# Softmax scores of a Perceiver block: one 2048-column maximum per head, the lower query part by TensorE and ScalarE, four reciprocals at once

## The diff under test

Scores are taken by VectorE in one pass of 2048 columns, so TensorE starts the scores of a head only after the whole pass of the head before, and VectorE its pass only after all 12 matmuls. The lower part of the queries is left in PSUM by a matmul with minus the identity on the upper part, and copied out by ScalarE in the next slot. Reciprocals of four heads are one instruction.

```diff
-    FIRST: {0: "v", 2: "v", 4: "v", 5: "a", 7: "a", 8: "v", 9: "a", 11: "a", 12: "v", 13: "a", 15: "a"},
+    FIRST: {0: "a", 2: "v", 4: "a", 5: "a", 7: "a", 8: "a", 9: "a", 11: "a", 12: "a", 13: "a", 15: "a"},
...
# TensorE
+            if not (kind == FIRST and j == 0):
+                pe.wait_ge(taken, at(s, NH, j))
             for h in range(2):
-                if not (kind == FIRST and j == 0):
-
-                    pe.wait_ge(taken, at(s, 2 * NH, 2 * j - 1 + h))
-
                 for q_part, c_part, c in ((0, 0, 0), (0, 1, 0), (0, 0, 1), (0, 1, 1), (1, 0, 0), (1, 0, 1)):
...
-                mm.then_inc(scored, 1)
+            mm.then_inc(scored, 1)
...
+        def lower_queries(s, j):
+
+            n = at(s, 4, 1 + sorted(QUERY_SLOTS).index(j))
+            group = QUERY_SLOTS.index(j)
+            pe.wait_ge(upper_ready, n)
+            if n == 1:
+                pe.wait_ge(minus_ready, 1)
+            pe.matmul(ps_m[:, :], minus[:, :], q_t[:, 0, 4 * group:4 * group + 4, :].rearrange("p n f -> p (n f)"),
+                      start=False, stop=True, skip_group_check=True).then_inc(lower_left, 1)
...
                     scores(kind, s, j)
+                    if j - 1 in QUERY_SLOTS and j - 1 in SMALL[kind]:
+                        lower_queries(s, j - 1)
                     if kind != LAST and 4 * j in BY_TENSOR:
                         add_unit(kind, s, 4 * j)
...
# ScalarE
+        def lower_of(s, j):
+
+            group = QUERY_SLOTS.index(j)
+            act.wait_ge(lower_left, at(s, 4, 1 + sorted(QUERY_SLOTS).index(j)))
+            act.activation(q_t[:, 1, 4 * group:4 * group + 4, :],
+                           ps_m[:, :].rearrange("p (n f) -> p n f", n=4), ACT.Copy).then_inc(small_out_a, 1)
...
                     for m in (4 * j + 2, 4 * j + 3):
                         unit_of(kind, s, par, m)
+                if j - 1 in SMALL[kind] and j - 1 in QUERY_SLOTS:
+                    lower_of(s, j - 1)
...
# VectorE
-                if pair:
+                if pair and j % 4 == 1:
 
                     p = (j - 5) // 2 % 8
-                    dve.wait_ge(exp_ready, at(s, NH, j - 3))
-                    dve.reciprocal(rsum[:, 2 * p:2 * p + 2], sums[:, 2 * p:2 * p + 2]).then_inc(rsum_ready, 1)
+                    dve.wait_ge(exp_ready, at(s, NH, j - 1))
+                    dve.reciprocal(rsum[:, 2 * p:2 * p + 4], sums[:, 2 * p:2 * p + 4]).then_inc(rsum_ready, 1)
...
-                        dve.memset(pace[:, h:h + 1], 0.0)
-                        lo, hi = h * (T // 2), (h + 1) * (T // 2)
-                        dve.tensor_tensor_reduce(probs[:, j % 2, lo:hi], ps_s[:, lo:hi], bias[:, par, lo:hi], -1.0 / Q_UP, HIGH,
-                                                 ALU.add, ALU.min, tops[:, h:h + 1]).then_inc(taken, 1)
-                    dve.wait_ge(taken, at(s, 2 * NH, 2 * j + 2))
-                    dve.tensor_scalar(negmax[:, j % 2:j % 2 + 1], tops[:, 0:1], tops[:, 1:2], PROB_UP,
-                                      ALU.min, ALU.add).then_inc(max_ready, 1)
...
+                    dve.memset(pace[:, 0:1], 0.0)
+                    dve.tensor_tensor_reduce(probs[:, j % 2, :], ps_s[:, :], bias[:, par, :], -1.0 / Q_UP, HIGH,
+                                             ALU.add, ALU.min, tops[:, 0:1]).then_inc(taken, 1)
+                    dve.wait_ge(taken, at(s, NH, j + 1))
+                    dve.tensor_scalar(negmax[:, j % 2:j % 2 + 1], tops[:, 0:1], PROB_UP, None, ALU.add).then_inc(max_ready, 1)
...
-                if SMALL[kind].get(j) == "v" and j in QUERY_SLOTS:
-                    group = QUERY_SLOTS.index(j)
-                    heads = slice(4 * group, 4 * group + 4)
-
-                    dve.wait_ge(upper_ready, at(s, 4, 1 + sorted(QUERY_SLOTS).index(j)))
-                    dve.tensor_tensor(q_t[:, 1, heads, :], ps_m[:, :].rearrange("p (n f) -> p n f", n=4),
-                                      q_t[:, 0, heads, :], ALU.subtract).then_inc(small_out_v, 1)
```

More of the change, by code:

```diff
@@ L40 @@
 SMALL = {
-    FIRST: {0: "v", 2: "v", 4: "v", 5: "a", 7: "a", 8: "v", 9: "a", 11: "a", 12: "v", 13: "a", 15: "a"},
-    MID: {0: "v", 1: "v", 2: "v", 3: "v", 4: "v", 5: "a", 6: "v", 7: "a", 8: "v", 9: "a", 10: "a",
-          11: "a", 12: "v", 13: "a", 14: "v", 15: "a"},
-    LAST: {0: "v", 1: "v", 3: "v", 5: "a", 6: "v", 7: "a", 9: "a", 10: "a", 11: "a", 13: "a", 14: "v",
+    FIRST: {0: "a", 2: "v", 4: "a", 5: "a", 7: "a", 8: "a", 9: "a", 11: "a", 12: "a", 13: "a", 15: "a"},
+    MID: {0: "a", 1: "v", 2: "v", 3: "v", 4: "a", 5: "a", 6: "v", 7: "a", 8: "a", 9: "a", 10: "a",
+          11: "a", 12: "a", 13: "a", 14: "v", 15: "a"},
+    LAST: {0: "a", 1: "v", 3: "v", 5: "a", 6: "v", 7: "a", 9: "a", 10: "a", 11: "a", 13: "a", 14: "v",
            15: "a", 17: "v", 19: "v", 20: "v", 21: "a", 22: "v"},
@@ L150, in cross_attention @@
     bf2 = sbuf(mem, "bf2", [1, 128])
-    tops = sbuf(mem, "tops", [128, 2])
+    tops = sbuf(mem, "tops", [128, 1])
     negmax = sbuf(mem, "negmax", [128, 2])
@@ L160, in cross_attention @@
     diag = sbuf(mem, "diag", [128, NDIAG, 128])
+    minus = sbuf(mem, "minus", [128, 128], F16)
     ps_s = psum(mem, "ps_s", [128, T])
@@ L181, in cross_attention @@
     small_out_a, small_out_v = sem("small_out_a"), sem("small_out_v")
-    upper_ready = sem("upper_ready")
+    upper_ready, lower_left, minus_ready = sem("upper_ready"), sem("lower_left"), sem("minus_ready")
     rsum_ready, y_added, base_ready = sem("rsum_ready"), sem("y_added"), sem("base_ready")
@@ L294, in body @@
                 if j == 0 and kind == FIRST:
+                    pool.tensor_scalar(minus[:, :], ident[:, :], -1.0, None, ALU.mult).then_inc(minus_ready, 1)
                     root(0, 1)
@@ L334, in scores @@
             if j == 12:
-                pe.wait_ge(small_out_v, small_count(kind, s, 0, "v"))
+                pe.wait_ge(small_out_a, small_count(kind, s, 0, "a"))
             elif j % 4 == 0 and kind != FIRST:
-                pe.wait_ge(small_out_v, small_count(FIRST if s == 1 else MID, s - 1, j + 4, "v"))
+                pe.wait_ge(small_out_a, small_count(FIRST if s == 1 else MID, s - 1, j + 4, "a"))
             bcol = (s % B) * T
+            if not (kind == FIRST and j == 0):
+                pe.wait_ge(taken, at(s, NH, j))
             for h in range(2):
-                if not (kind == FIRST and j == 0):
-                    pe.wait_ge(taken, at(s, 2 * NH, 2 * j - 1 + h))
                 for q_part, c_part, c in ((0, 0, 0), (0, 1, 0), (0, 0, 1), (0, 1, 1), (1, 0, 0), (1, 0, 1)):
@@ L408, in queries @@
                 mm = pe.matmul(ps_m[:, i * 128:(i + 1) * 128], w_score[:, 4 * group + i, :], x_t[:, :],
-                               start=True, stop=True)
+                               start=i == 0, stop=True, skip_group_check=True)
             mm.then_inc(small, 1)
+        def lower_queries(s, j):
[6 more added lines that the diff above has]
+                      start=False, stop=True, skip_group_check=True).then_inc(lower_left, 1)
         def small_product(kind, s, j):
@@ L475, in scaled_pair @@
             act.wait_ge(small, small_count(kind, s, j))
-            act.wait_ge(rsum_ready, at(s, 8, p + 1))
+            act.wait_ge(rsum_ready, at(s, 4, p // 2 + 1))
             if p == 0 and kind != FIRST:
@@ L580, in add_head @@
                     dve.wait_ge(small_out_v, small_count(kind, s, j - 2, "v"))
-                dve.wait_ge(rsum_ready, at(s, 8, (j - 5) // 2 + 1))
+                dve.wait_ge(rsum_ready, at(s, 4, (j - 5) // 4 + 1))
             else:
@@ L617, in body @@
-                    dve.wait_ge(taken, at(s, 2 * NH, 2 * j + 2))
-                    dve.tensor_scalar(negmax[:, j % 2:j % 2 + 1], tops[:, 0:1], tops[:, 1:2], PROB_UP,
-                                      ALU.min, ALU.add).then_inc(max_ready, 1)
+                    if not (kind == FIRST and j < 2):
+                        dve.wait_ge(lower_part, at(s, NH, j - 1))
+                    dve.wait_ge(scored, at(s, NH, j + 1))
+                    if not (kind == FIRST and j == 0):
+                        dve.wait_ge(max_ready, at(s, NH, j))
@@ new lines, in body @@
+                    if j == 0 and kind != FIRST:
+                        dve.wait_ge(bias_added, at(s, UNITS, 0))
+                    dve.memset(pace[:, 0:1], 0.0)
[3 more added lines that the diff above has]
+                    dve.tensor_scalar(negmax[:, j % 2:j % 2 + 1], tops[:, 0:1], PROB_UP, None, ALU.add).then_inc(max_ready, 1)
```

## The computation

```python
def attention(x, src, dist, bias, Wq, Wk, Wv, Wo, Wth, bth, Wto, bto):   # x: 4x128x128, src: 4x2048x128
    q = jnp.einsum('bfd,dnh->bfnh', x, Wq) * H ** (-0.5)                 # N = 16 heads, H = 64
    k = jnp.einsum('btd,dnh->btnh', src, Wk)
    v = jnp.einsum('btd,dnh->btnh', src, Wv)
    hbias = jax.nn.relu(dist[..., None] @ Wth + bth)                     # K = 32 hidden units for each (query, key)
    qs_bias = (hbias @ Wto + bto)[..., 0]
    logits = jnp.einsum('btnh,bfnh->bnft', k, q) + bias + qs_bias[:, None]
    w = jax.nn.softmax(logits, axis=-1)
    out = jnp.einsum('bnft,btnh->bfnh', w, v)
    return jnp.einsum('bfnh,nhd->bfd', out, Wo)

for i in range(4):
    x = x + attention(norm(x), src, dist, bias, ...)
    x = x + jax.nn.relu(norm(x) @ Wf1[i] + bf1[i]) @ Wf2[i] + bf2[i]
```

## Where the time went without the edit

| | |
|---|---|
| median time | 2358.31 us |
| time of the profiled execution | 2356.86 us |
| its span | 2355.1 us |
| TensorE matmuls busy | 2006.6 us (85%) |
| VectorE busy | 2029.1 us (86%) |
| ScalarE busy | 1910.3 us (81%) |
| GpSimd busy | 1723.4 us (73%) |
| mean granted TensorE clock | 0.944 of full |

### Its profile

One profiled execution on the slowest core, in us unless ns is written; L12 is line 12 of the kernel. 1 busy time (PEld: TensorE's weight loads), 2 busy tenths in 40 slices (PEclk: granted clock), 3 DMA queues, 4 the chain that ended last, 5 costly groups with the idle time before them and its releaser, 6 DMA issues. The chain is left out here.

```text
span 2355.1 us, 34587 instructions
## 1 busy us (share of the span) xinstructions
PE 2006.6 (85%) x12337; PEld 1338.8 (57%) x12337; DVE 2029.1 (86%) x3335; ACT 1910.3 (81%) x2201; POOL 1723.4 (73%) x725
## 2 busy tenths in 40 slices
PE   3768988898988888898889898889889888988779
PEld 3735555555655555565555555555555555655666
DVE  6989999999999999999999999999999999952442
ACT  5878989898989898898989898989889898833153
POOL 3337879787878888787978787888878797898100
PEclk8679999999999999999999999999999999998789
DMA  6648888878888888888888887888788877787300
GB/s 221 233 124 165 161 155 159 154 153 179 155 163 173 159 170 154 166 165 164 157 170 153 171 153 147 171 168 169 153 181 154 174 136 152 135 154 142 81 1 6
DMA packets 1100895, 359.04 MB, mean 152 GB/s; under 512 B 1075310, under 2 KB 1087284, under 8 KB 1092404
## 3 DMA queue, kind: packets, MB, share of 16 engines
q1 hardware_dynamic: 1096316, 356.61, 75.2%
q10 hardware_dynamic: 4408, 0.22, 0.1%
HBM read 75.47 MB, written 12.85 MB: 38 GB/s over the span
## 5 line engine op out<-in xcount | busy, mean ns | idle before, releaser
L469 ACT ACTIVATE unit<-side,gw_all 128x1024 f32<-128x1024 f32 x960 | 1139.2, 1234 | 11.3 <-DVE ps_g L568 2.9
L269 POOL TENSOR_TENSOR part<-probs,part 128x2048 f16<-128x2048 f32 x256 | 1046.5, 4088 | 20.5
L568 DVE SCALAR_TENSOR_TENSOR ps_g<-unit,gw_all,ps_g 128x1024 f32<-128x1024 f32 x780 | 1002.1, 1285 | 67.8 <-PE ps_g L386 18.2
L372 PE MATMUL ps_u<-probs_t,ctx_h 128*128 128x256 f16 x6144 | 778.0, 279 | 23.0 <-DMA probs_t<-part 23.0
L372 PEld LDWEIGHTS ps_u<-probs_t,ctx_h 128*128 128x128 f16 x6144 | 614.3, 100 | 220.0 <-issue 114.1
L265 POOL CAST part<-probs 128x2048 f16<-128x2048 f32 x256 | 483.9, 1890 | 331.0 <-ACT probs L499 330.9
L499 ACT ACTIVATE probs<-probs,negmax 128x2048 f32<-128x2048 f32 x256 | 512.4, 2002 | 259.2 <-DVE negmax L618 259.1
L347 PE MATMUL ps_s<-ctx_t,q_t 128*128 128x512 f16 x3072 | 706.2, 380 | 2.9 <-DVE tops L615 2.9
L615 DVE CUSTOM_DVE_ANT_0 probs<-ps_s,bias 128x1024 f32<-128x1024 f32 x512 | 608.5, 1220 | 16.0 <-PE ps_s L347 9.6
L347 PEld LDWEIGHTS ps_s<-ctx_t,q_t 128*128 128x128 f16 x3072 | 301.1, 98 | 314.4 <-DVE tops L615 3.9
L386 PE MATMUL ps_g<-unit,diag 128*128 128x512 f32 x480 | 272.3, 696 | 227.0 <-DVE ps_g L568 219.3
(11 more groups left out here) (196 smaller groups left out, 1319.7 us busy)
## 6 DMA issues: line engine op xcount, KB each, us to landing
side<-in_fside_BxSxS SPq DMA_DIRECT2D x16, 1024.0 KB, 6.8
mask<-in_mask_Bx1x1xS_ff SPq DMA_DIRECT2D x16, 1024.0 KB, 6.3
ctx_h<-ctx_parts SPq DMA_DIRECT2D x15, 1024.0 KB, 6.2
probs_t<-part SPq DMA_TRANSPOSE x512, 4.3
ctx_parts<-ctx_h SPq DMA_DIRECT2D x4, 1024.0 KB, 6.5
score_weights<-w_score SPq DMA_DIRECT2D x4, 1024.0 KB, 4.3
value_weights<-w_value SPq DMA_DIRECT2D x4, 1024.0 KB, 4.8
w<-in_L_ffn_w SPq DMA_DIRECT2D x16, 256.0 KB
```

Of the source, the lines that this page charges most:

```text
L269: pool.tensor_tensor(part[:, j % 2, 1, :], probs[:, j % 2, :], part[:, j % 2, 0, :], ALU.subtract).then_inc(lower_part, 1)
L372: mm = pe.matmul(ps_u[:, 0:256], ctx_h[:, own, c_part, k, :], probs_t[:, par, p_part, k, :, :].rearrange("p h f -> p (h f)"), start=k == 0 ...
L469: act.activation(unit[:, m % 4, :], side[:, lo:lo + T // 2], ACT.Relu, scale=gw(to, k), bias=gw(to, K + k)).then_inc(unit_ready, 1)
L568: dve.scalar_tensor_tensor(out=bias[:, 1 - par, lo:hi] if k == K - 1 else ps_g[:, :], in0=unit[:, m % 4, :], scalar=gw(s + 1, 2 * K + k), ...
```

## A guess before measuring

VectorE looked like the limit, but in even heads the pass would wait for TensorE's scores. Per pair plus about 0.8 minus 0.15 us, 120 x 0.65 = +78 us, somewhat more for slow units: 2442 us, range 2370 to 2500.

## Timing with the edit

New time over old: 1.0196, so slower.

The changed kernel takes 2405.4 us (2401.35 to 2408.94, 4 runs) against 2361.09 us for the kernel before in the same comparison: a ratio of 1.0196, interval 1.018 to 1.0213. It is slower by 44 us.

What follows compares the result with a forecast made beforehand.

Steps and rivals of the forecast that it cites:

- The later even pass: VectorE's pass in even heads must wait for all of TensorE's scores: plus about 0.8 us a pair of heads.
- The saving in the pass itself: One VectorE pass over the scores in place of two of 1.22 us: minus 0.15 us a pair.
- what stands behind the even pass: Rest of the pair up to TensorE's next unit: given no term of its own in the sum for a 16.21 us pair.
- Stretches of TensorE at the lower clock: TensorE's slow units (3.34 us rather than 1.96) after an idle stretch: as frequent or more so, adding somewhat to 78 us.
- off the path: VectorE's subtraction of 0.68 us every fourth head, just before the odd pass: TensorE's unit has already started, so no gain.
- VectorE's savings count: Rival: even scores come earlier, lateness under 0.2 us, VectorE's savings count partly: about 2320 us; chance of faster 0.14.
- the work taken off VectorE: About 0.3 us a head from the single pass, plus the 0.68 us subtraction every fourth head: near 110 us over 256 heads.

## Afterwards

### Why the prediction was right, and what it mis-sized

The forecast was slower, 2442 us with a range of 2370 to 2500. Measured was 2405.4 us against 2361.1. A pair, below, is an odd head and the even one after it, from one of TensorE's units of the bias to the next.

**The main cause: the scores of every even head come too late for a pass that needs all of them.** In each odd head TensorE adds one unit of the next bias, and can start it only when VectorE has added the unit before, just ahead of its odd pass (in 103 of 119 pairs this add was what ended TensorE's wait; in 16 it was ScalarE's making of the unit). The unit, the mixing and the 12 score matmuls of the even head then take TensorE 7.6 us at full clock. VectorE, with its odd pass and three units, is ready sooner: in the mean it stood idle 1.18 us ahead of the even pass, against 0.14 in the kernel before. With two passes of 1024 columns it could start on the first half of the scores; with one of 2048 it waits. Its idle time for scores rose from 43.5 to 179.9 us, while its work fell by 94.5 us. Splitting the passes again in the changed kernel gave 2325.4 us, so the one pass costs 80 us; having one pass in the even heads alone kept the whole loss (2412.5 us).

**The later even pass** was put at 0.8 us a pair, from two pairs. Measured over 115 pairs it starts 8.22 us after TensorE's unit rather than 7.47, 0.75 us later. Right.

**The saving in the pass itself** was put at 0.15 us a pair; from the pass's start to the next add it went from 2.56 to 2.42 us. Right.

**The step that was mis-sized: what stands behind the even pass.** The sum took this as unchanged, and so gave 0.65 us a pair, 78 us in all; measured were 0.38 us and 44 us. The forecast came out on the right side with a loss nearly twice the measured one. Missed was the unit that starts each half of the bias, twice a step, in an even head. It is the one whose both inputs lie in SBUF (the others read ps_g in PSUM). Group lines of the kernel before and of the changed one:

```profile
L568 DVE SCALAR_TENSOR_TENSOR ps_g<-unit,gw_all,mask 128x1024 f32<-128x1024 f32 x30 | 70.4, 2345 | 0.2 <-issue 0.2
```

```profile
L589 DVE SCALAR_TENSOR_TENSOR ps_g<-unit,gw_all,mask 128x1024 f32<-128x1024 f32 x30 | 42.1, 1405 | 0.0
```

These 30 adds got 28 us shorter in all, a quarter of a microsecond a pair: with the 0.14 us of the pass, all that came back. The timelines tell why. First the kernel before, VectorE and GpSimd, then the changed kernel:

```profile
1036.27 4.10 POOL L269 TENSOR_TENSOR part<-probs,part 128x2048 f16<-128x2048 f32 x1
...
1038.76 2.69 DVE L568 SCALAR_TENSOR_TENSOR ps_g<-unit,gw_all,mask 128x1024 f32<-128x1024 f32 x1
```

```profile
927.72 4.09 POOL L270 TENSOR_TENSOR part<-probs,part 128x2048 f16<-128x2048 f32 x1
...
931.45 1.45 DVE L589 SCALAR_TENSOR_TENSOR ps_g<-unit,gw_all,mask 128x1024 f32<-128x1024 f32 x1
```

In the kernel before the add begins in the middle of GpSimd's subtraction (1036.27 to 1040.37) and ends 1.08 us after it. In the changed kernel the even pass, and with it the add, come later, when the subtraction has 0.36 us left; the add takes 1.45 us and ends 1.09 us after it. With no GpSimd instruction beside it such an add takes 1.28 to 1.30 us. This is no accident of two places: in the traces of six forms of the kernel (one pass or two, in all heads or in the even ones, and once with some score matmuls doubled) 120 of these adds begin while that subtraction has more than 0.15 us left, and every one of them ends 1.09 us behind it (1.085 to 1.096), however early it began. The Trainium skill, page "SBUF — State Buffer", section "Who interferes with whom", says that a VectorE instruction with two inputs in SBUF contends with a GpSimd instruction that reads SBUF, and calls such contention an exclusive lock on the ports that the two share. These times agree, but for 0.2 us of the add that does not wait. No run varied the placing of the add alone. The three kernels with one pass in the even heads that change nothing in TensorE's scores besides have the add at 1404, 1405 and 1466 ns in the mean, and the changed kernel with two passes has it at 2410.

**Stretches of TensorE at the lower clock** (the stretch from TensorE's unit to the even scores takes about 6.5 us there instead of 4.86) were to be "as frequent or more so", since the idle time ahead of the unit grows, and the sum had some 6 us for this. The idle time did grow, from 1.87 to 2.16 us in the mean, but the stretches at the lower clock were 31 rather than 32 of 115. With the one pass alone, the lower queries still subtracted by VectorE, they were 71 of 116, and the kernel took 2475.2 us. On TensorE these two kernels differ ahead of the units of heads 1, 5, 9 and 13, where the changed kernel has one more matmul, for the lower queries. It takes 0.22 us out of the idle time: ahead of heads 5, 9 and 13 TensorE idled 1.87 to 1.94 us with it and 2.09 to 2.11 without, ahead of head 1 2.17 and 2.44. With it none of the 58 stretches behind these four heads was at the lower clock, without it 32 of 58. The run in which some score matmuls of heads 3, 7, 11 and 15 were done twice (2394.5 us) fits this in part: there the idle time ahead of heads 1 and 9 grew again, to 2.25 and 2.09 us, and 22 of their stretches were at the lower clock in spite of the matmul. So the matmul as the reason is likely, but not shown: no run adds or removes it alone, and in the kernel before idle times of 1.93 us ahead of head 5 were followed by the lower clock too. Either way, once there is one pass, the part of the change that seemed to be about VectorE was worth 70 us, nearly all of it through TensorE's clock.

**The subtraction taken off VectorE is "off the path".** Right only for a kernel with one pass and the same clock: pairs without a low-clock stretch are equally long with and without it (15.90 and 15.86 us). With two passes the even pass waits for VectorE itself in most pairs (it stood idle only 0.14 us ahead of it in the mean), and there the subtraction and the reciprocals were on the path: taking them away, with the two passes kept, made the kernel 32 us faster (2357.7 to 2325.4). This is what the prediction's rival, VectorE's savings count, would have needed: they count as long as the pass can start on half the scores. (The prediction put the work taken off VectorE near 110 us; its own terms, 0.3 us a head and 0.68 us in every fourth, give 120 over 256 heads, and VectorE's busy time fell by 94.5 us. The forecast doesn't use this number.)

### What to carry to other kernels

Splitting a pass over PSUM costs a fixed part twice, here 0.14 us a head in the pass, but lets the consumer start before the producer has finished; look, head by head, which of the two is late before joining the halves. An average of 8 us a head with VectorE hardly idle hid that every second head was within 1 us of being bound by TensorE. And measure the parts of a combined change alone: here one part gained 32 us and the other lost 80 (or 117 without the first, most of the difference through TensorE's clock).

### What the runs showed of the hardware

- TensorE's clock fell in many pairs after an idle stretch of 2.1 to 2.9 us, and stayed full after others as long: the same 32 matmuls took 6.50 us at a mean clock of 0.74 instead of 4.80 us. The Trainium skill, page "TensorE: Matmul & The Clock Gate", section "What's actually happening", says that the clock has two levels, 1.2 and 2.4 GHz, set by how busy TensorE has been recently. The trace agrees in the levels (1.00 in one stretch, 0.50 inside another). How long TensorE idled just before does not settle by itself when it falls: behind head 7 of the changed kernel, idle stretches of 2.87 to 2.91 us were followed by the lower clock in 10 cases and by the full clock in 5.
- One VectorE add of 128 x 1024 with both inputs in SBUF took 1.28 to 2.85 us, by where GpSimd's subtraction of 4.1 us stood beside it, and ended 1.09 us behind the subtraction each of the 120 times that it began with more than 0.15 us of it left; making VectorE later made this add shorter.
